# A hint for the loop's closing branch, on each engine, in a two-layer attention kernel

**Trace summary.** The page is one execution under the profiler, slowest core; times in us unless marked ns, Lnnn a source line. Parts: engine busy times, 40 slices in busy tenths (PEclk is TensorE's granted clock), DMA queues, the critical chain, the costliest instruction groups (busy, mean ns, idle before and its releaser), DMA issues.

```text
span 4321.9 us, 60534 instructions
## 1 busy us (share of the span) xinstructions
PE 4152.4 (96%) x21312; PEld 2351.6 (54%) x21312; DVE 2568.9 (59%) x3118; ACT 1640.4 (38%) x2069; POOL 2411.4 (56%) x1162
## 2 busy tenths in 40 slices
PE   8999999999999999999899999999999999999999
PEld 5555555555555555555455555555555555555554
DVE  5665666656566565666666556465564655646554
ACT  3434424344244352434434334243341434424243
POOL 3646736457265572755636547374573646736375
PEclk9999999999999999999999999999999999999999
DMA  2011010110100101001110010101001010010101
GB/s 80 20 35 38 18 50 20 32 38 20 50 20 26 44 20 50 20 24 60 32 59 25 30 40 20 49 20 38 31 20 49 20 47 32 10 54 15 49 1 35
DMA packets 108766, 145.48 MB, mean 34 GB/s; under 512 B 6848, under 2 KB 72512, under 8 KB 108224
## 3 DMA queue, kind: packets, MB, share of 16 engines
q1 hardware_dynamic: 108480, 141.51, 10.3%
HBM read 107.93 MB, written 33.55 MB: 33 GB/s over the span
## 4 chain that ended last, share of the span: by engine, by line
PE 89%; DVE 4%; issue 3%; ACT 3%; POOL 1%; DMA 0%; ACTq 0%; DVEq 0%; SPq 0%; POOLq 0%
PE acc_ps L499 21%; PE scores_ps L470 14%; PE work_ps L395 14%; PE scores_ps L526 10%; PE scores_ps L437 9%; PE max_ps L450 8%; PE scores_ps L477 5%; PE scores_ps L395 3%; PE work_ps L507 3%; PE work_ps L458 2%; DVE xn L783 1%; DVE half_max L816 1%; DVE g_dev L764 1%; ACT x_in L629 1%; ACT e L659 1%
## 5 line engine op out<-in xcount | busy, mean ns | idle before, releaser
L1008 POOL TENSOR_TENSOR e_sum<-e_sum,e 128x1024 f32<-128x1024 f32 x768 | 1868.3, 2433 | 440.6 <-ACT e L659 400.3
L816 DVE TENSOR_REDUCE half_max<-max_ps 128x2 f32<-128x1024 f32 x1024 | 1252.9, 1224 | 911.6 <-PE max_ps L450 910.5
L659 ACT ACTIVATE e<-scores_ps 128x1024 f32<-128x1024 f32 x1024 | 997.2, 1022 | 724.6 <-PE scores_ps L477 708.3
L499 PE MATMUL acc_ps<-e,v 128*64 128x512 f32 x4096 | 1017.3, 618 | 0.0
L1005 POOL TENSOR_TENSOR e_sum<-e 128x1024 f32<-128x1024 f32 x128 | 306.9, 2398 | 973.8 <-ACT e L659 973.8
L395 PE MATMUL work_ps<-xn,wqk 128*128 128x512 f32 x2496 | 639.7, 404 | 9.9 <-DVE xn L783 9.9
L450 PE MATMUL max_ps<-k_high,q_high 64*128 64x512 f32 x2048 | 478.9, 463 | 124.5 <-DVE half_max L816 84.7
L395 PEld LDWEIGHTS work_ps<-xn,wqk 128*128 128x128 f32 x2496 | 455.9, 190 | 190.7 <-issue 91.3
L499 PEld LDWEIGHTS acc_ps<-e,v 128*64 128x64 f32 x4096 | 252.6, 138 | 476.0 <-issue 452.6
L450 PEld LDWEIGHTS max_ps<-k_high,q_high 64*128 64x128 f32 x2048 | 195.6, 187 | 540.3 <-issue 303.9
L829 DVE RECIPROCAL inv_sum<-inv_sum 128x128 f32<-128x128 f32 x512 | 450.9, 920 | 59.8 <-ACT inv_sum L671 59.8
(11 more groups left out here) (83 smaller groups left out, 3345.5 us busy)
## 6 DMA issues: line engine op xcount, KB each, us to landing
x_in<-middle SPq DMA_DIRECT2D x64, 512.0 KB, 3.4
x_in<-in_x SPq DMA_DIRECT2D x56, 512.0 KB, 3.6
x_res<-in_x SPq DMA_DIRECT2D x64, 256.0 KB, 3.1
middle<-y_out SPq DMA_DIRECT2D x64, 256.0 KB, 2.5
x_res<-middle SPq DMA_DIRECT2D x64, 256.0 KB, 3.2
out<-y_out SPq DMA_DIRECT2D x64, 256.0 KB, 2.0
heads_out<-in_x SPq DMA_DIRECT2D x4, 512.0 KB, 6.1
wo<-in_wo SPq DMA_DIRECT2D x2, 1024.0 KB, 8.0
```

What stands on the lines that cost most here:

```text
L499: mm = pe.matmul(acc_ps[OWN[head], :], v[:, jt, at:at + D], e[:, jt % RING, head, :], start=jt == 0, stop=jt == KT - 1)
L659: nc.scalar.activation(e[:, jt % RING, :, :], scores_ps[:, 2 * (jt % 2):2 * (jt % 2) + 2, :], ACT.Exp)\
L816: nc.vector.tensor_reduce(half_max[:, half, it, :], max_ps[:, :, :], AX_X, ALU.max, negate=True)\
L1008: nc.gpsimd.tensor_tensor(total, total, new, ALU.add).then_inc(sum_done.sem, 1)
```

**Starting point.**

| what | value |
|---|---|
| median of 3 runs | 4327.94 us (4326.52 to 4329.61) |
| the profiled execution | 4323.7 us, its span 4321.9 us |
| granted TensorE clock, mean | 0.981 |
| busy: PE, DVE, POOL, ACT | 96%, 59%, 56%, 38% |
| instructions: all, PE, PEld | 60534, 21312, 21312 |
| chain that ended last: PE, DVE, issue, ACT | 89%, 4%, 3%, 3% |
| DMA queue of instructions (q8) | 199 packets, 3.26 MB |

**Reference program.**

```python
# layer 0, per image; layer 1 is alike, with no layer norm
x = _group_norm(hidden_states, gn_gamma, gn_beta)
x = x.reshape(B, C, H * W).transpose(0, 2, 1)
q, k, v = x @ wq.T + bq, x @ wk.T + bk, x @ wv.T + bv      # 8 heads of 64
scores = jnp.einsum('bhid,bhjd->bhij', q * scale, k)
probs = jax.nn.softmax(scores.astype(jnp.float32), axis=-1)
ctx = jnp.einsum('bhij,bhjd->bhid', probs, v)
out = _layer_norm(ctx @ wo.T + bo, ln_gamma, ln_beta)
return (out + residual) / RESCALE
```

**Patch.** On each of the five engines the two loops are opened by `nc.Fori` with the engine's name in place of the engine's own `Fori`, with `hint_back_edge=True`. This puts a branch hint as the engine's first instruction of every iteration; it names the compare-and-branch that closes the loop. The bodies, waits and counts stay as they are. The diff, without the hunks of ScalarE, VectorE and GpSimd, which are the same:

```diff
@@ sync engine
-            with sp.Fori(0, B - 1) as b:
+            with nc.Fori(0, B - 1, engines=[sp.engine], hint_back_edge=True) as b:
                 body(b, 0, b, x, b + 1, False)
...
-            with sp.Fori(0, B - 1) as b:
+            with nc.Fori(0, B - 1, engines=[sp.engine], hint_back_edge=True) as b:
                 body(b + B, 1, b, middle, b + 1, False)
@@ TensorE
-            with pe.Fori(0, B - 1) as b:
+            with nc.Fori(0, B - 1, engines=[pe.engine], hint_back_edge=True) as b:
                 body(b, 0, 0)
             body(B - 1, 0, 1)
-            with pe.Fori(0, B - 1) as b:
+            with nc.Fori(0, B - 1, engines=[pe.engine], hint_back_edge=True) as b:
                 body(b + B, 1, 1)
             body(2 * B - 1, 1, None)
```

More of the change, by code:

```diff
@@ L735, in _ @@
             act.wait_ge(w_low, PIECES)
-            with act.Fori(0, B - 1) as b:
+            with nc.Fori(0, B - 1, engines=[act.engine], hint_back_edge=True) as b:
                 body(b, 0, 0, False)
             body(B - 1, 0, 1, True)
-            with act.Fori(0, B - 1) as b:
+            with nc.Fori(0, B - 1, engines=[act.engine], hint_back_edge=True) as b:
                 body(b + B, 1, 1, False)
@@ L963, in _ @@
                     split_w(0, 2 + CT + n, first_raw(2 + CT + n))
-            with dve.Fori(0, B - 1) as b:
+            with nc.Fori(0, B - 1, engines=[dve.engine], hint_back_edge=True) as b:
                 body(b, 0, 0, False)
             body(B - 1, 0, 1, True)
-            with dve.Fori(0, B - 1) as b:
+            with nc.Fori(0, B - 1, engines=[dve.engine], hint_back_edge=True) as b:
                 body(b + B, 1, 1, False)
@@ L1037, in _ @@
             coefficients(0, 0)
-            with pool.Fori(0, B - 1) as b:
+            with nc.Fori(0, B - 1, engines=[pool.engine], hint_back_edge=True) as b:
                 body(b, 0, 0)
             body(B - 1, 0, 1)
-            with pool.Fori(0, B - 1) as b:
+            with nc.Fori(0, B - 1, engines=[pool.engine], hint_back_edge=True) as b:
                 body(b + B, 1, 1)
```

**Outcome.** Change in run time: -1.3%.

| what | before | after |
|---|---|---|
| median | 4327.32 us (4326.52 to 4329.61) | 4271.89 us (4270.27 to 4272.78) |
| ratio, 95% interval | 1 | 0.9871, 0.9859 to 0.9883 |
| the profiled execution's span | 4321.9 us | 4270.9 us |
| mean granted clock | 0.981 | 0.989 |
| PE busy | 4152.4 us | 4130.2 us |

A forecast was written before the change was run, and what follows sets the result against it. TensorE was taken to bound the kernel (busy 96% of the span, 89% of the chain of waits). Six branches at 5.63 us and six at 4.34 made 59.8 us: 4327.9 - 59.8 = 4268 us, range 4260 to 4305.

The forecast's parts named there:

- The 12 waits of TensorE at the loop heads, 38.4 us, are waits for code: Ahead of an image's first L450 matmul: 12 idle times put down to issue, ended by no semaphore, read as waiting for code.
- The price of a way back: L458 transposes to first half_max wait: 14.41 us over a branch, 8.78 straight; layer 1 13.12; six branches each, 59.8 us.
- nothing behind the branch is bound by another engine: Behind the branch at the loop heads: all 59.8 us go if the announcement brings the code in time.
- What is added costs nothing: In every loop iteration: one added instruction per engine, taken as nothing.
- The other engines' waits lie behind TensorE's: At the other engines' own branches: they start waiting on TensorE again at once, so theirs were given no time.
- The announcement could be forgotten over 270 us, or crowd out the code inside the body: Loop bodies: forgotten, nothing moves (within 0.2%, chance 0.08); crowding out the next block, waits inside, near 4700 us (slower 0.04).
- the forecast of 140 of 199 for TensorE: Crowding-out case: TensorE's 42,624 of 60,534 instructions taken as some 140 of 199 instruction packets, at 2.7 us each.

**Why the prediction was right, and where it was not.**

The main cause of the measured 55.4 us (4327.3 to 4271.9 us, ratio 0.9871) is that TensorE and VectorE no longer wait for the code at the head of the loop when the loop goes back. Written out without loops, the kernel took 4268.7 us, 55.5 us less than before on the same chip; the loops thus cost that much, and the hint gives nearly all of it. With the hint on TensorE alone it took 4284.2 us (ratio 0.9904), with the hint on TensorE and VectorE 4271.5 us (0.9875), and with the hint on all engines but TensorE 4325.3 us (1.0001).

*The 12 waits of TensorE at the loop heads, 38.4 us, are waits for code.* Right. They have shrunk to 6 of 0.5 us, and in the kernel without loops there are none. In each of the 12 waits a packet of 16 KB began in q8, an instruction queue, 2.9 to 3.4 us before the matmul that waited (L450, the first matmuls of an image); after the change none begins in the 3 us before it at the six ways back of layer 0. The instruction queue q8 has 10 packets less with the hint at the head of TensorE's loops, and none less when only the other engines have theirs. The Trainium skill ("Runtime: NRT & Kernel Launch", section "Instruction fetch mechanics") says that prefetching is sequential, and that a taken branch to code outside the window held by the engine stalls until that code has been fetched. By that rule the trace agrees: without the hint, waits of 2.5 to 3.9 us at each branch back, and none where the code runs on straight.

*The price of a way back is read from an image entered without one: 5.63 us in layer 0, 4.34 in layer 1, 59.8 in all.* The method was right, and the sizes were off in both terms, in opposite ways; that the sum came within 4.4 us of the measured gain is in part luck. Both prices were taken from the first way back of a layer. In layer 0 the first was the cheapest: the stretch from the transposes at the end of an image (L458) to the first wait for half_max in the next was 14.41 us there and 15.01 to 15.21 us at the other five, against 9.3 to 9.4 us after the change. The six iterations of layer 0 (from the transposes at 327.92 to those at 1965.02, and from 330.82 to 1928.43) took 1637.1 us and now take 1597.6: 39.5 us, where 33.8 had been forecast. Of this 33.6 us lie at the heads, near the forecast because two errors cancel: the six stretches together were 3.3 us dearer than six times the first, and the hint leaves 3.5 us of the way back standing. The rest, 0.8 to 1.2 us in each of five images and 0.5 us in the first, lies behind a wait of 4.4 us in mid-image, whose length is unchanged but behind which less work runs at the lower clock: in image 2, in the six microseconds from just before its end, the granted clock was 0.50 (743 to 749) and is 0.72 (735 to 741). Why is not shown.

In layer 1 the first way back was one of the dear ones. Here are all six, from the timeline of the kernel before, and behind them the image of layer 1 that is entered straight:

```profile
2512.93 0.50 PE L450 MATMUL max_ps<-k_high,q_high 64*128 64x512 f32 x2 [2.74 <-issue]
...
2778.69 0.50 PE L450 MATMUL max_ps<-k_high,q_high 64*128 64x512 f32 x2 [2.65 <-issue]
...
2786.94 0.50 PE L450 MATMUL max_ps<-k_high,q_high 64*128 64x512 f32 x2 [0.42 <-DVE half_max L816]
...
3042.26 0.49 PE L450 MATMUL max_ps<-k_high,q_high 64*128 64x512 f32 x2 [2.67 <-issue]
...
3307.95 0.49 PE L450 MATMUL max_ps<-k_high,q_high 64*128 64x512 f32 x2 [2.73 <-issue]
...
3571.52 0.50 PE L450 MATMUL max_ps<-k_high,q_high 64*128 64x512 f32 x2 [2.76 <-issue]
...
3836.91 0.51 PE L450 MATMUL max_ps<-k_high,q_high 64*128 64x512 f32 x2 [2.53 <-issue]
...
4097.20 0.60 PE L458 MATMUL work_ps<-consts,neg_max 128*65 128x128 f32 x4
4098.15 0.49 PE L450 MATMUL max_ps<-k_high,q_high 64*128 64x512 f32 x2 [0.35 <-DVE v L808]
...
4106.37 0.50 PE L450 MATMUL max_ps<-k_high,q_high 64*128 64x512 f32 x2 [0.42 <-DVE half_max L816]
```

The waits are alike, but only behind three of them (2512.93, 3042.26, 3571.52) was the lower clock granted: from the first L450 to the first wait for half_max it is 9.75 to 9.79 us there and 8.24 to 8.28 us behind the other three (2778.69 to 2786.94 is 8.25). From the transposes on, the six stretches took 73.7 us, and six times the first would be 78.7. Then the price was read against the wrong image: the 8.78 us taken off are those of layer 0, while the image of layer 1 that is entered straight takes 9.17 us (4097.20 to 4106.37), 2.3 us less gain over six. It is longer because TensorE waits there for the last tile of v, which is VectorE's: so it is not true that nothing behind the branch is bound by another engine. After the change this wait is 0.7 us at each of the six heads, where the kernel without loops has 0.35, so that the heads gain 16.5 us (73.74 to 57.27). And from 2248.10 (2214.84 after) to the end layer 1 went from 2073.8 to 2056.1 us, 17.7 us where 26.0 had been forecast.

*What is added costs nothing.* Wrong by 3.3 us of the profiled execution. The hint also stands in the last iteration, in which the branch is not taken. Where layer 0's loop is left, TensorE now waits 1.98 us for issue before a group of matmuls (L395), and the next ten run at the lower clock; that image takes 286.4 us where it took 283.1. With the hint on TensorE alone the wait was 2.5 us, with the hint on TensorE and VectorE 2.3 us; with a hint that says not taken in the last iteration it was gone and the image took 282.8 us. So this comes of the direction of the hint. It fits that the head of the loop was fetched ahead and the code behind it only in the wait: in q8 a packet of 16 KB begins there at 1931.82 us, and none where the wait is gone. Where layer 1's loop is left, nothing of the kind shows: 9.19 us from the transposes to the first wait for half_max, where it was 9.17. As an instruction the hint costs nothing that can be measured (put right before the increment and the branch, where it also brings nothing, the ratio was 1.0008, interval 0.9998 to 1.0018).

*The other engines' waits lie behind TensorE's.* Wrong, and hidden in the sum only because all engines got the hint. It holds while TensorE waits, since all stand at once. With the hint on TensorE alone, VectorE waits 2.5 to 3.2 us for its code at each of the six loop heads of layer 0 (17.5 us together), its first half_max comes late, and TensorE's second matmul pair waits for that: layer 0's six iterations took 16.1 us more than with all hints. ScalarE, GpSimd and the sync engine did lie behind (with the hint on TensorE and VectorE alone all of the gain was there), and in layer 1 VectorE had no such wait. There no code was fetched for it at all: q14, the queue that loses 30 of its 87 packets with VectorE's hint, has in that same kernel no packet from 2480 to 4080 us, nearly the whole loop of layer 1, while at the loop heads of layer 0 it has them in each wait (the first at 330.82 and 330.97 us, before VectorE began at 333.21).

*The announcement could be forgotten over 270 us, or crowd out the code inside the body.* Neither happened: inside the loops TensorE has no other wait for issue, and there are fewer instruction packets, not more. The packets are also not shared out by number of instructions, as the forecast of 140 of 199 for TensorE had it: queue q8 changed with TensorE's hint alone and q14 with the others'.

The sum of the profiled executions: 39.5 + 17.7 us of gain in the two layers, less 3.3 us behind the loop of layer 0, less 2.1 us before the first image's transposes (61.65 to 63.72) and 0.8 us in image 0, makes the 51.0 us between the spans of 4321.9 and 4270.9 us. The loss ahead of the transposes was in part a first load of x that landed later (VectorE's first statistics began at 7.15 us and not 6.55); it is not tied to the change by any run, and in the traces of the six other kernels these transposes begin anywhere from 62.3 to 63.4 us. The medians lie 55.4 us apart, since the profiled execution of before, 4323.7 us, was 3.6 us under its median and that of the change, 4272.7 us, 0.8 us over its own.

**What to carry to other kernels.**

Count the waits for "issue" at the head of a loop, and look for instruction packets in them: if there are as many as taken branches and no semaphore ends them, price one against an iteration of the same loop's body that is entered straight, and look at all of them, since the same wait may or may not bring the lower clock behind it. Give the hint to the bounding engine first, at the head of the body and not right before the branch (nothing between was tried), and then to the engine that it hands its first tile to: here TensorE alone gave 40 us, TensorE and VectorE 55 us, the other three nothing. A hinted loop can have a price where it is left, 3.3 us for one of the two loops in this trace and nothing for the other, so look there too; the more iterations a loop has, the less this weighs.

**What was not expected of the hardware.**

- The hint acts over an iteration of some 265 us and gets within about 3 us of a program without loops (4271.9 and 4268.7 us).
- Waits of the same length have different prices: after 2.5 to 2.8 us of idling the clock fell at three ways back of layer 1 (1.5 us more) and not at the three others; after 3.5 to 3.9 us it fell at all six of layer 0. In the kernel whose hint takes its direction from a register it fell even after a wait of 0.67 us, at the first head of layer 0 (granted 0.72 over the next six us), and at none of the other five after 0.57 to 0.65 us.
- The packets of instructions split by engine: q8 follows TensorE's hint (199 to 189) and q14 the others' (87 to 57 with VectorE's, to 26 with all four).
- With the hint on TensorE alone, VectorE waits for its code at the heads of layer 0's loop (six times, 17.5 us) and shows no such wait in layer 1's, over which queue q14 fetches nothing (no packet from 2480 to 4080 us). It fits that a way back has no price for an engine whose code is not fetched anew.
- With the hint on all engines a wait for issue appears where layer 0's loop is left (1.98 us) and none where layer 1's is. Why stays open.
